# Keys and values as three fp32r products, a new order of the batch loop, and an early start of the logits' weight products

## The edit

From batch 5 on, GpSimd splits the transposed context into a high and a low fp32r part, once the weights Wk and Wv have been split in the same way; keys and values are then three fp32r products each in place of one in fp32. The order of the pieces in the loop is new on all engines: scores 9 to 12 of a batch come one iteration earlier, k_remainder of the second half and the statistics of x1 one iteration later, with one more iteration at the end. The products for the logits' weights (gate_part, in iterations 0 to 3 of the query groups before) are made ahead of the query groups, and Wg and Wo are loaded ahead of Wq. Several tiles now share memory. In the experts' part ScalarE has one more wait.

```diff
+        cTh, cTl = ([sb(f"cT{p}{i}", [128, LK2], F32R) for i in range(4)] for p in "hl")
+        wkh, wkl = (sb(f"wk{p}", [128, 2, 128], F32R) for p in "hl")
+        wvh, wvl = (sb(f"wv{p}", [128, D], F32R) for p in "hl")
...
+        FIRST, LAST, G = -2, B + 2, B // 4
+        EARLY_K, DVE_COPIES, EARLY_C = 4, 6, 5
...
             x_group(0)
+            sp.wait_ge(mean_set, 1)
+            sp.dma_start(wg[:, :, 0:NE], w.Wg.rearrange("(k p) n -> p k n", p=128)).then_inc(wg_loaded, 16)
+            sp.dma_start(wo[:, :, 0:D], w.Wo.rearrange("(k p) n -> p k n", p=128)).then_inc(wo_loaded, 16)
             sp.dma_start(wq_raw[:], w.Wq.rearrange("(k p) n -> p k n", p=128)).then_inc(wq_loaded, 16)
...
+            def context_high(b):
+                pool.wait_ge(ct_copied, b + 1)
+                pool.tensor_copy(cTh[b % 4][:, 0:LK], cT[b % 4][:]).then_inc(ct_split, 1)
+
+            def context_low(b):
+                pool.wait_ge(ct_split, 2 * (b - EARLY_C) + 1)
+                pool.tensor_tensor(cTl[b % 4][:, 0:LK], cT[b % 4][:], cTh[b % 4][:, 0:LK].bitcast(F32), ALU.subtract).then_inc(ct_split, 1)
+
             for m in range(FIRST, LAST):
                 if live(m + 5, EARLY_K):
                     k_low_part(m + 5, 0)
-                if live(m - 1):
-                    logits(m - 1)
+                if live(m + 6, EARLY_C):
+                    context_high(m + 6)
+                    context_low(m + 6)
                 if live(m + 5, EARLY_K):
                     k_low_part(m + 5, 1)
+                if live(m - 1):
+                    root(m - 1)
+                    x2_of(m - 1)
+                    logits(m - 1)
                 if live(m + 1):
                     x_biased(m + 1)
...
             def keys_at_once(m, b, t):
                 bank_free(m, C_PIECES, f"keys{t}")
...
+                pe.wait_ge(ct_split, 2 * (b - EARLY_C) + 2)
+                pe.matmul(out, wkh[:, t, :], cTh[b % 4][:], start=True, stop=False)
+                pe.matmul(out, wkh[:, t, :], cTl[b % 4][:], start=False, stop=False)
+                pe.matmul(out, wkl[:, t, :], cTh[b % 4][:], start=False, stop=True).then_inc(k_ready[t], 1)
...
             def values(b, nth):
...
+                    pe.matmul(out, cTh[b % 4][:, k0:k0 + n], wvh[:], start=True, stop=False)
+                    pe.matmul(out, cTh[b % 4][:, k0:k0 + n], wvl[:], start=False, stop=False)
+                    last = pe.matmul(out, cTl[b % 4][:, k0:k0 + n], wvh[:], start=False, stop=True)
...
             pe.wait_ge(ident_set, 3)
+            pe.wait_ge(mean_set, 2)
+            pe.wait_ge(wg_loaded, 16)
+            for k in range(2):
+                last = pe.matmul(pS[1][:, 256:256 + NE], mean_of, wg[:, k, 0:NE], start=(k == 0), stop=(k == 1))
+            last.then_inc(gate_made, 1)
+            pe.wait_ge(wo_loaded, 16)
+            for k in range(2):
+                for r in range(2):
+                    last = pe.transpose(pS[0][:, r * D + k * 128:r * D + (k + 1) * 128], wo[:, k, r * 128:(r + 1) * 128],
+                                        T.ident[:])
+            last.then_inc(gate_made, 1)
             x_transposes(0)
...
                 q_rest(j, 2, 1)
-                gate_part(j)
...
                 if live(0):
+                    act.wait_ge(T.idx_ready, count(i, r, 0, 2, 2))
                     for g in range(3):
                         scaled(g)
```

More of the change, by code:

```diff
@@ L25 @@
 PAIRED = LK - LK % 2
+LK2 = LK + LK % 2
 KPAD = 384
@@ L88, in attention @@
         xnT = sb("xnT", [128, 2, 4 * LQ])
+        tail, xn_flat = room[:, 24 * LQ:], xnT[:].rearrange("p k n -> p (k n)")
+        k_rest = [tail[:, t * LK:(t + 1) * LK] for t in range(2)]
+        cTh, cTl = ([sb(f"cT{p}{i}", [128, LK2], F32R) for i in range(4)] for p in "hl")
+        wkh, wkl = (sb(f"wk{p}", [128, 2, 128], F32R) for p in "hl")
+        wvh, wvl = (sb(f"wv{p}", [128, D], F32R) for p in "hl")
         qp = sb("qp", [128, 3, B // 2, 2, 2 * LQ], BF16)
         kp = [sb(f"kp{i}", [128, 3, 2, KPAD], BF16) for i in range(2)]
-        k_rest = [sb(f"k_rest{t}", [128, LK]) for t in range(2)]
         kst = [sb(f"kst{i}", [ROWS + 2, H, KPAD], BF16) for i in range(4)]
@@ L97, in attention @@
         woT = P[0][:].rearrange("p c n -> p (c n)")[:, 0:2 * D].rearrange("p (k n) -> p k n", k=2)
-        mean_of, xgT, bo_wide = P[1][:, 0, 0:128], P[1][:, 0, 128:128 + LQ], P[1][:, 1, 0:2 * LQ].rearrange("p (k n) -> p k n", k=2)
-        bv_wide = P[1][:, 2, 0:2 * LQ].rearrange("p (k n) -> p k n", k=2)
-        O = sb("O", [128, 4 * LQ])
+        mean_of, xgT, bo_wide = P[1][:, 0, 0:128], P[1][:, 0, 128:128 + LQ], P[0][:, 1, 64:64 + 2 * LQ].rearrange("p (k n) -> p k n", k=2)
+        bv_wide = P[0][:, 2, 0:2 * LQ].rearrange("p (k n) -> p k n", k=2)
+        O = tail[:, 2 * LK:2 * LK + 4 * LQ]
         nm = sb("nm", [LQ, H])
@@ L105, in attention @@
         rd = sb("rd", [LQ, 4, 4])
-        cc = [sb(f"cc{i}", [LQ, D]) for i in range(2)]
-        ccT = sb("ccT", [128, 2 * LQ])
+        cc = [wk_raw[0:LQ, :], sb("cc1", [LQ, D])]
+        ccT = xn_flat[:, 2 * D:2 * D + 2 * LQ]
         xb = [sb(f"xb{i}", [LQ, D]) for i in range(2)]
-        x1 = [sb(f"x1_{i}", [LQ, D]) for i in range(2)]
-        x2 = [sb(f"x2_{i}", [LQ, D]) for i in range(2)]
+        x1 = [xn_flat[0:LQ, i * D:(i + 1) * D] for i in range(2)]
+        x2 = [wq_raw[0:LQ, i] for i in range(2)]
         stats, mv = sb("stats", [LQ, 6]), [sb(f"mv{i}", [LQ, 2]) for i in range(2)]
@@ L279, in _ @@
                     stack_keys(m + 4, (0, 1))
+                    stack_keys(m + 4, (2, 3))
+                if live(m - 2):
+                    results(m - 2)
+                if live(m + 2, 1):
+                    row_max(m + 2)
+                if live(m + 4, 3):
+                    stack_keys(m + 4, (4, 5))
                 if live(m + 1):
                     x_again(m + 1)
[L282 to L288, removed]
+                if live(m + 6, 4):
+                    stack_queries((m + 6) // 2, (3, 4, 5) if (m + 6) % 2 else (0, 1, 2))
                 if live(m + 7, 6):
                     context(m + 7)
-                if live(m - 1):
-                    results(m - 1)
             for p in range(2):
@@ L377, in _ @@
             act.activation(bq[:], bq_raw[:], ACT.Copy, scale=float(DK) ** -0.5).then_inc(bq_ready, 1)
+            act.wait_ge(gate_made, 2)
+            act.activation(woT.rearrange("p k n -> p (k n)"), pS[0][:], ACT.Copy).then_inc(wot_copied, 1)
             root(1)
@@ L420, in _ @@
                 if live(m + 1):
+                    scores(m + 1, 2)
                     scores(m + 1, 3)
+                if live(m + 5, EARLY_K):
+                    k_mid_part(m + 5, 0)
+                if live(m + 2, 1):
+                    values(m + 2, 0)
+                if live(m + 1):
                     scores(m + 1, 4)
@@ L424, in _ @@
                 if live(m + 2, 1):
-                    values(m + 2, 0)
+                    values(m + 2, 1)
                 if live(m + 1):
@@ L428, in _ @@
                 if live(m + 2, 1):
-                    values(m + 2, 1)
+                    m_copy(m + 2)
+                if live(m + 1):
+                    scores(m + 1, 7)
                 if live(m):
@@ L436, in _ @@
                 if live(m + 1):
-                    scores(m + 1, 7)
-                if live(m + 2, 1):
-                    m_copy(m + 2)
+                    scores(m + 1, 8)
                 if live(m + 5, EARLY_K):
@@ L442, in _ @@
                 if live(m + 1):
-                    scores(m + 1, 8)
                     scores(m + 1, 9)
[L445 to L448, removed]
                     scores(m + 1, 10)
-                    scores(m + 1, 11)
                 if live(m + 6, 5):
                     ct_copy(m + 6)
+                if live(m + 1):
+                    scores(m + 1, 11)
+                if live(m + 5, EARLY_K):
+                    k_mid_part(m + 5, 1)
                 if live(m + 1):
@@ L545, in added @@
                 if b == 0:
-                    dve.wait_ge(xg_biased, 1)
+                    dve.wait_ge(scaled, 4)
                 wait(dve, lg_done, b - 1)
-                dve.tensor_tensor(lgx[p][:], pM[0][0:LQ, D:DX], xg[:, b, :], ALU.add).then_inc(lgx_set, 1)
+                dve.tensor_tensor(lgx[p][:], pM[0][0:LQ, D:DX], xg[:, b, :], ALU.add)
                 dve.tensor_tensor(xo[:], pM[0][0:LQ, 0:D], xb[p][:], ALU.add).then_inc(x1_ready, 1)
@@ L586, in _ @@
                 x_norm(0, b)
+            dve.wait_ge(gate_made, 1)
+            dve.tensor_tensor(wgc[:], wg[:, :, 0:NE], pS[1][:, 256:256 + NE].unsqueeze(1).to_broadcast([128, 2, NE]), ALU.subtract)\
+               .then_inc(gate_kept, 1)
             x_statistics(1)
             x_copies(dve, 0)
+            dve.wait_ge(gate_made, 3)
+            dve.tensor_copy(wo[:, :, D:DX], pS[1][:, 256:256 + 2 * NE].rearrange("p (k e) -> p k e", k=2)).then_inc(gate_kept, 1)
             x_scale(1)
@@ L636, in _ @@
```

(190 more changed lines are left out.)

62 lines of the change are left out of this document (8 added, 54 removed).

## What the kernel has to compute

```python
xn = layernorm(x)
q = xn @ Wq + bq                 # 16 heads of 16
k = ctx @ Wk + bk
v = ctx @ Wv + bv
attn = softmax(q k^T / 4)
x = x + tanh(g_xattn) * ((attn v) @ Wo + bo)
S = sigmoid(layernorm(x) @ Wg).T          # 8 experts
G, I = top_k(S, 896)                      # each expert picks 896 tokens
hid = gelu(layernorm(x)[I] @ W1 + b1)
out = (hid @ W2 + b2) * G                 # scattered and added
x = x + tanh(g_ffn) * scatter_add(out, I)
```

## Baseline

| what | before |
|---|---|
| median of 3 runs | 879.79 us (879.17 to 880.84) |
| the profiled execution, its own time / span | 878.82 us / 876.8 us |
| busy in the span: TensorE, VectorE, ScalarE, GpSimd | 792.2, 647.3, 566.3, 409.8 us |
| TensorE busy from 20 to 60 us (groups of queries) | 33.63 of 40 us |
| start of the context's transposes in two successive iterations | 299.80 and 311.82 us |
| GpSimd's subtraction over 128x375 (`k_low_part`), mean of one | 908 ns |

### One profiled run, no edit

One profiled execution on the slowest core, in us unless ns is written; L12 is line 12 of the kernel. 1 busy time (PEld: TensorE's weight loads), 2 busy tenths in 40 slices (PEclk: granted clock), 3 DMA queues, 4 the chain that ended last, 5 costly groups with the idle time before them and its releaser, 6 DMA issues. The chain is left out here.

```text
span 876.8 us, 22206 instructions
## 1 busy us (share of the span) xinstructions
PE 792.2 (90%) x8304; PEld 652.9 (74%) x8304; DVE 647.3 (74%) x1600; ACT 566.3 (65%) x1196; POOL 409.8 (47%) x531
## 2 busy tenths in 40 slices
PE   5889999999999999999993029999999999999995
PEld 3544788888888888888872017989898888888895
DVE  6767888888888889888853876787676766765542
ACT  2545878888887888887772125656657584839470
POOL 4554145544445544455434502565556564744504
PEclk9999999999999999999997559999999999999998
DMA  8661677777776777776412104162535444352303
GB/s 181 163 145 37 134 172 174 171 168 177 179 179 172 168 170 186 172 182 162 118 46 68 51 4 146 49 148 52 138 61 129 99 92 129 74 136 57 43 1 42
DMA packets 96482, 104.62 MB, mean 119 GB/s; under 512 B 12016, under 2 KB 92544, under 8 KB 96384
## 3 DMA queue, kind: packets, MB, share of 16 engines
q1 hardware_dynamic: 84128, 88.50, 40.1%
q0 software_dynamic: 10752, 14.69, 9.7%
q10 hardware_dynamic: 1504, 0.12, 0.2%
HBM read 39.60 MB, written 14.68 MB: 62 GB/s over the span
## 5 line engine op out<-in xcount | busy, mean ns | idle before, releaser
L505 DVE TENSOR_REDUCE a_nm<-a_pS 112x1 f32<-112x375 f32 x350 | 181.4, 540 | 35.6 <-PE a_pS L881 30.9
L1849 PE MATMUL e_p<-w2hl,e_hh 128*128 128x512 f32 x440 | 156.9, 397 | 0.0
L872 PEld LDWEIGHTS a_pT<-a_qst,a_kst 98*128 98x128 bf16 x1536 | 112.9, 98 | 38.1 <-issue 6.5
L1643 POOL DMA_INDIRECT out_dram<-e_y,e_idx x56 | 89.1, 1592 | 110.7 <-ACT e_y L1682 100.0
L872 PE MATMUL a_pT<-a_qst,a_kst 98*128 98x112 bf16 x1536 | 138.0, 212 | 1.7 <-ACT a_room L322 1.1
L718 POOL TENSOR_TENSOR a_kp<-a_k_rest,a_kp 128x375 bf16<-128x375 f32 x56 | 50.7, 908 | 170.3 <-ACT a_kp L342 170.3
L1851 PE MATMUL e_p<-w2hl,e_hl 128*128 128x256 f32 x440 | 122.9, 279 | 0.0
L881 PE MATMUL a_pS<-a_kst,a_qst 96*112 96x375 bf16 x350 | 111.9, 329 | 1.9 <-DVE a_nm L505 1.7
L1729 DVE TENSOR_TENSOR e_hl<-e_hid,e_hh 128x384 fp32r<-128x384 f32 (+1 forms) x128 | 77.8, 623 | 47.2 <-ACT e_hh L1675 46.4
L322 ACT ACTIVATE a_P<-a_pT 128x448 f32<-128x448 f32 x192 | 97.0, 541 | 23.8 <-PE a_pT L872 23.6
L322 ACT ACTIVATE a_room<-a_pT 128x448 f32<-128x448 f32 x192 | 100.0, 539 | 10.4 <-PE a_pT L872 10.3
(11 more groups left out here) (277 smaller groups left out, 1683.7 us busy)
## 6 DMA issues: line engine op xcount, KB each, us to landing
a_kst<-a_kp SPq DMA_DIRECT2D x192, 192.0 KB, 3.5
w<-in_L_ffn_W_dram SPq DMA_DIRECT2D x16, 1024.0 KB, 6.6
a_qst<-a_qp SPq DMA_DIRECT2D x96, 112.0 KB, 3.4
a_craw<-in_ctx_dram SPq DMA_DIRECT2D x32, 128.0 KB
a_room<-in_x_dram SPq DMA_DIRECT2D x8, 448.0 KB, 5.1
a_xb<-in_x_dram SPq DMA_DIRECT2D x32, 112.0 KB, 3.0
out_dram<-a_x SPq DMA_DIRECT2D x32, 112.0 KB, 2.0
xn_scratch<-a_x SPq DMA_DIRECT2D x32, 112.0 KB, 2.2
```

What stands on the lines that cost most here:

```text
L505: dve.tensor_reduce(nm[:, h:h + 1], s_bank(b, h)[0:LQ, 0:LK], AXX, ALU.max, negate=True).then_inc(s_used, 1)
L872: last = pe.matmul(pT[u % 2][:, j * LQ:(j + 1) * LQ], kst[b % 4][:, h, c * 128:(c + 1) * 128], q_of(b, slice(None), h), start=True, stop=True)
L1643: pool.indirect_dma_start(out=out, out_offset=bass.IndirectOffsetOnAxis(ap=idx[r % 2][:, g:g + 1], axis=0), in_=y[g][:], in_offset=None, c ...
L1849: pe.matmul(p2[g % 2][:], hh[:, f, rows], T.w2hl[r % 2][:, f].rearrange("p q d -> p (q d)"), start=(f == 0), stop=(f == 7), skip_group_che ...
```

## Expected

TensorE was taken to bound the loop over batches. From 880 us, 12 us for the loop and 1 us for the beginning came off, giving 867 us, 8 times in 10 between 857 and 876.

## Timing with the edit

The edit saved 1.6% of the run time.

The new kernel takes 865.53 us (median of 4 runs, 864.10 to 865.79) where the kernel before, timed beside it, takes 879.48 us: a ratio of 0.9841, 95% interval 0.9826 to 0.9856, so about 14 us faster. The profiled execution has a span of 864.0 us, against 876.8 us before.

A forecast was written before the change was run, and what follows sets the result against it.

The forecast's parts named there:

- The term for the loop: Loop over batches: 0.45 us less per batch, in 27 batches from batch 5 on, about 12 us.
- The main step: Loop over batches, bound by TensorE: three fp32r products shorten two keys products by 0.12 us each, three values chunks by 0.07.
- The fear that weight loads would eat the values' part: Values in the loop: three 256-column products follow each other, so weight loads could eat the 3 x 0.07 us saved per batch.
- The term for the beginning: Beginning: four gate steps no longer make TensorE wait on VectorE, but Wq lands behind Wo; 1 us gained in all.
- The new order mainly moves work in time: Loop order: no gain or loss of its own counted; VectorE at 87% still fits a batch of 11.5 us.
- GpSimd has room: Loop: two more GpSimd passes over 128x375, about 0.9 us each; room for 1.8 us in a batch of 12.0 us.
- The strongest way to the other side: Loop: keys and values wait for the split context; TensorE waiting 1 us more than saved per batch gives 907 us; slower 0.10.

## Afterwards

### Why the prediction came out as it did

The prediction was 867 us, from about 12 us in the loop and 1 us at the beginning; measured were 865.5 us. The term for the loop was right. That the sum came so close is also luck: two other steps missed, in opposite directions.

**The main step held.** It said that TensorE bounds the loop, and that keys and values as three fp32r products shorten an iteration by 0.45 us in 27 batches. The iteration went from 12.02 to 11.59 us, 0.43 us less, half of it from the keys and half from the values; a keys product went from 0.63 to 0.51 us and a chunk of values from 0.43 to 0.35 us. With plain fp32 put back, and all else new, the kernel took 877.6 us and its iteration 12.02 us. So the main cause of the 14 us is that these products hold TensorE for less time: 12.1 us by the medians of that run, 11.6 us between the first and the last batch in its trace. The fear that weight loads would eat the values' part did not come true: three 256-column products followed each other at 0.12 us. What the order adds is small: in the order before, with fp32r products, some iterations grew to as much as 12.18 us, and TensorE waited 2.5 us in all for row maxima.

**The term for the beginning was too small.** "1 us in all" was given for the gate products, the small products that make the logits' weights, which no longer make TensorE wait on VectorE among the query groups. With them alone made early, in the old order and in plain fp32, the kernel took 873.9 us, 6.7 us less than before. Before, TensorE's timeline of the third and fourth query groups read:

```profile
35.84 0.59 PE L807 MATMUL a_pS<-a_xnT,a_wg 128*32 128x112 f32 x16 [1.21 <-ACT a_P L394]
...
40.35 1.06 PE L833 MATMUL a_pS<-a_wgc,a_P 128*128 128x8 f32 x8 [0.79 <-DVE a_xg L489]
...
45.60 0.59 PE L807 MATMUL a_pS<-a_xnT,a_wg 128*32 128x112 f32 x16 [0.45 <-DVE a_wo L616]
```

After, the same products of those groups:

```profile
33.95 0.59 PE L827 MATMUL a_pS<-a_xnT,a_wg 128*32 128x112 f32 x16
...
41.92 0.59 PE L827 MATMUL a_pS<-a_xnT,a_wg 128*32 128x112 f32 x16
```

The third group took 9.76 us and now takes 7.97 us. Gone are a wait for VectorE ahead of the small product, the product itself (0.91 us, 40.35 to 41.26), and a second wait, for its copy (1.21 us ahead of the third group, 0.45 us ahead of the fourth). With the gate products alone made early, the first four groups became shorter in this way by 0.7, 2.1, 1.8 and 1.7 us, 6.2 us in all. The prediction counted neither these waits nor the small products one by one. Two more terms, not expected, nearly cancel. The first group's product with Wg starts 1.6 us later (19.16 us, before 17.61), behind the new products and the earlier loads of Wg and Wo. And the fifth group is 1.7 us shorter, with the same products: TensorE's clock had fallen there before and did not fall in this trace (last section).

**"The new order mainly moves work in time" was wrong: it costs at the start.** With plain fp32 the new order took 877.6 us and the old one 873.9 us, 3.8 us less. In the fp32r kernel the old order took 864.05 us against 865.53 us, which the intervals don't tell apart. Batch 0's first transposes come 6.56 us later in the new order, and three traces take that apart (all with fp32r products, us):

| | old order | new order | new order, gate products late |
|---|---|---|---|
| start of the first exponents | 80.53 | 83.04 | 89.48 |
| from there to batch 0's weighted sums | 8.70 | 11.36 | 8.76 |
| from there to its first transposes | 3.38 | 4.77 | 4.76 |

The first exponents start 2.5 us later, since four more scores, which wait for VectorE's maxima, stand ahead of them. The next stretch is 2.7 us longer, and that is TensorE's clock, which fell there (last section): in the third kernel, with the same order and the clock at full level, it is as short as in the old one. The last 1.4 us are no loss, as the transposes only have a later place in the iteration, and the last iterations make up for it. In plain fp32 the three differences are 1.7, 1.2 and 1.5 us, and another 0.8 us stand behind the last batch's transposes. In exchange, with fp32r products, the new order spares the 2.5 us of waits for row maxima. So the early gate's gain and the new order's loss covered each other in a comparison of the two traces alone (batch 0's transposes came 0.85 us earlier than before). In plain fp32, 6.7 us gained less 3.8 us lost are 2.9 us; the prediction's 1 us comes within 2 us of that only because both were left out.

**"GpSimd has room" was right in the result, but for a weaker reason than stated.** The prediction compared its busy time with the period. It also put the two passes at 1.8 us, and they last 0.50 and 0.99 us. What counts is how long ahead of the keys product the split is done. With GpSimd's low pass over the context made three times, the split lasted 2.1 us longer, each iteration 1.4 us longer, and the kernel took 906.4 us, though GpSimd had idle time left; so 0.7 us had been to spare. The strongest way to the other side that the prediction named, a wait for the split in every batch, was thus a real one, 0.7 us away.

### What to carry to other kernels

Where one engine's list of work is closed, the price of an exchange can be read from distances between starts, product by product, and holds in the total; the waits of a stage that is not closed have to be counted one by one too, as its mean busy share hides them. Two traces of a change with several parts show the sum at each mark and not the parts: leave one part out at a time, since a gain and a loss can meet at the same mark. And for a helper engine on a chain, look at how long ahead of its reader it finishes, not at its share.

### What the hardware showed that was not expected

TensorE's clock fell to half at the start of the new order's loop, while it had work. The windows view of the new kernel, then of the kernel with the old order and fp32r products (granted clock in the column PEclk):

```profile
80.00:85.00 5.00, 3.81 (x17) 2.23 (x17) 4.86 (x12) 1.09 (x2) 3.05 (x13) 0.70 0.55 139
85.00:90.00 5.00, 5.00 (x29) 3.75 (x28) 2.83 (x8) 2.82 (x7) 0.90 (x1) 0.62 0.00 0
```

```profile
80.00:85.00 5.00, 4.66 (x43) 3.48 (x44) 4.91 (x11) 3.18 (x7) 3.02 (x13) 1.00 0.95 186
85.00:90.00 5.00, 4.93 (x71) 3.80 (x72) 4.80 (x12) 4.89 (x13) 0.80 (x1) 1.00 0.11 33
```

What that costs is seen on two keys products of the new kernel, both in fp32, one inside that stretch and one behind it:

```profile
84.41 1.46 PE L916 MATMUL a_pO<-a_cT,a_wk 128*128 128x375 f32 x2
85.66 0.52 PE L873 MATMUL a_pS<-a_kst,a_qst 96*112 96x375 bf16 x1
...
90.10 0.79 PE L916 MATMUL a_pO<-a_cT,a_wk 128*128 128x375 f32 x2
90.73 0.36 PE L864 MATMUL a_pT<-a_qst,a_kst 98*128 98x112 bf16 x4
```

The first took 1.25 us, the second 0.63 us: twice the time, so 1.2 GHz there and 2.4 GHz behind it, and the 0.70 and 0.62 of the windows are mixtures of the two. The Trainium skill, "TensorE: Matmul & The Clock Gate", section "What's actually happening", gives its clock gate these two states; the trace agrees. In the new kernel this stretch, from the first exponents to batch 0's weighted sums, took 11.36 us; with the same order, the gate products late and the clock at 1.00 from 80 to 100 us, it took 8.76 us. So the fall cost 2.6 us.

What makes the clock fall is open. Before it fell, TensorE had waited for VectorE's maxima five times, 2.0 us from 70 to 84 us, the longest time 0.59 us. The kernel with the gate products late has the same five waits, 2.0 us with the longest 0.59, ahead of its loop, and the clock did not fall there: the scores put ahead, with their waits, are not enough by themselves. The fall at the loop's start stood in the traces of all three kernels that join the new order and the early gate products (with plain fp32 and with the longer split, too), and in neither of the two that join the old order and the early gate products.

A second such fall lies among the query groups of the kernel before, behind a wait of 2.20 us, with a granted clock of 0.66 from 60 to 65 us. The new kernel has the same wait, and its clock stayed at 1.00:

```profile
61.17 3.33 PE L788 MATMUL a_pO<-a_xnT,a_wq 128*128 128x448 f32 x4 [2.20 <-DVE a_kp L531]
```

```profile
55.83 1.74 PE L816 MATMUL a_pO<-a_xnT,a_wq 128*128 128x448 f32 x4 [2.21 <-DVE a_kp L539]
```

The first line is of the kernel before, the second of the new one. Of the seven kernels' traces three have this fall (the one before, the one with the gate products late, the one with the longer split), and the group of queries is then 1.5 to 1.7 us longer. So part of what the early gate products seem to bring at the start is the clock, and what decides which kernel meets it was not found.
